# Gated cross-attention block on one core: probabilities with 24 empty columns, values in one piece, a new order on all engines

**Profile.** How to read it: one execution, slowest core, us unless ns; L and a number is a source line. 1 busy time by engine, 2 the same in 40 slices (tenths; PEclk the granted TensorE clock), 3 DMA queues, 4 the chain that set the end, 5 groups by cost and what they waited for, 6 DMA issues and landing times.

```text
span 274.6 us, 6202 instructions
## 1 busy us (share of the span) xinstructions
PE 257.6 (94%) x1911; PEld 203.4 (74%) x1915; DVE 242.3 (88%) x636; ACT 183.9 (67%) x790; POOL 140.6 (51%) x178
## 2 busy tenths in 40 slices
PE   8879699768999999999999999999999999999996
PEld 3446597555777886888888878887787878788874
DVE  1588959999999999999899899998989999999893
ACT  1417659978978977685868888776797862525421
POOL 0278633882056367653562439191855646276540
PEclk9999659999999999999999999999999999999999
DMA  5993000000000000010000000000000000000011
GB/s 119 339 372 96 1 0 2 0 5 0 2 1 2 1 2 0 1 42 0 7 14 4 20 2 0 0 23 1 23 0 21 1 21 1 19 9 31 19 41 39
DMA packets 9063, 8.82 MB, mean 32 GB/s; under 512 B 1580, under 2 KB 8519, under 8 KB 9031
## 3 DMA queue, kind: packets, MB, share of 16 engines
q1 hardware_dynamic: 7255, 7.63, 8.7%
q10 hardware_dynamic: 1776, 0.79, 1.1%
HBM read 6.33 MB, written 2.10 MB: 31 GB/s over the span
## 4 chain that ended last, share of the span: by engine, by line
PE 62%; DVE 22%; issue 5%; POOL 5%; ACT 4%; DVEq 0%; POOLq 0%
PE psT L1906 11%; PE psO L2104 8%; PE psO L2048 6%; PE psG L2079 6%; PE psG L2084 5%; PE psG L2080 5%; PE psO L2061 4%; PE psO L1993 4%; PE psS L2012 3%; ACT probs L363 3%; PE psT L1901 3%; PE psS L2016 1%; DVE negmax L874 1%; POOL rstd L1682 1%; DVE wm L808 1%
## 5 line engine op out<-in xcount | busy, mean ns | idle before, releaser
L363 ACT ACTIVATE probs<-psS,negmax 128x77 f32<-128x77 f32 x256 | 80.1, 351 | 11.7 <-DVE negmax L874 11.3
L363 ACT ACTIVATION_READ_ACCUMULATOR probs<-psS,negmax 128x1 f32 x256 | 59.2, 232 | 0.0
L2104 PE MATMUL psO<-wdT,hT 128*128 128x256 f32 x180 | 43.7, 380 | 0.0
L2079 PE MATMUL psG<-wgh,xqh 128*128 128x512 f32 (+1 forms) x96 | 41.0, 427 | 0.8 <-DVE h L980 0.7
L1747 POOL TENSOR_TENSOR ha<-hc,ha 128x704 f32<-128x704 bf16 x15 | 24.1, 1604 | 26.9 <-DVE ha L1009 26.9
L2080 PE MATMUL psG<-wgl,xqh 128*128 128x512 f32 (+1 forms) x96 | 36.0, 375 | 0.0
L2104 PEld LDWEIGHTS psO<-wdT,hT 128*128 128x128 f32 x180 | 32.4, 190 | 4.0 <-issue 0.4
L1675 POOL TENSOR_TENSOR ve<-mv,eps 128x1 f32<-128x1 f32 x32 | 9.7, 303 | 49.6 <-DVE mv L913 33.9
L389 ACT ACTIVATE pT<-psT 128x512 f32<-128x512 f32 (+1 forms) x48 | 26.1, 551 | 9.9 <-PE psT L1906 9.6
L874 DVE TENSOR_REDUCE negmax<-psS 128x8 f32<-128x616 f32 x32 | 25.3, 791 | 4.4 <-PE psS L2016 4.3
L1906 PE MATMUL psT<-ident,probs 128*128 128x128 f32 x160 | 26.6, 283 | 2.5 <-ACT probs L363 2.2
(11 more groups left out here) (126 smaller groups left out, 615.8 us busy)
## 6 DMA issues: line engine op xcount, KB each, us to landing
out_x<-X SPq DMA_DIRECT2D x16, 128.0 KB, 1.7
X<-in_x SPq DMA_DIRECT2D x2, 512.0 KB, 10.4
wraw<-in_L_ffn_w_down SPq DMA_DIRECT2D x1, 704.0 KB, 9.6
wraw<-in_L_ffn_w_gate ACTq DMA_DIRECT2D x1, 640.0 KB, 8.9
wraw<-in_L_ffn_w_up SPq DMA_DIRECT2D x1, 640.0 KB, 8.1
vblk<-in_vmask SPq DMA_DIRECT2D x2, 320.0 KB, 7.6
X<-in_x SPq DMA_DIRECT2D x4, 128.0 KB, 6.0
X<-in_x SPq DMA_DIRECT2D x2, 256.0 KB, 9.7
```

The lines of the kernel that those rows point to most:

```text
L363: ins = act.activation(probs[:, p, hd * S:(hd + 1) * S], psS[:, g % 2, k * S:(k + 1) * S], ACT.Exp, bias=negmax[:, p, hd:hd + 1], accum_ou ...
L2079: pe.matmul(o, xqh[:, p, k], wgh[:, k, at:at + w], start=(k == 0), stop=False)
L2104: ins = pe.matmul(psO[bank][:, 0:D], hT[:, n % 2, c * P:(c + 1) * P], wdT[:, c, :], start=(c == DOWN[0]), stop=(c == DOWN[-1]))
```

**Timings so far.**

- median of 3 runs: 277.19 us (275.52 to 277.41)
- the profiled execution's own time: 276.51 us
- span of its trace: 274.6 us
- granted TensorE clock, mean: 0.981
- PE busy: 257.6 us (94%)
- DVE busy: 242.3 us (88%)
- ACT busy: 183.9 us (67%)
- POOL busy: 140.6 us (51%)
- chain that ended last, by engine: PE 62%, DVE 22%, issue 5%, POOL 5%, ACT 4%

**Reference program.**

```python
# _L0_xattn_ref: queries = layernorm(x), keys = values = ctx
q, k, v = heads(queries @ Wq + bq), heads(keys @ Wk + bk), heads(values @ Wv + bv)
weights = jax.nn.softmax(jnp.einsum('bhld,bhsd->bhls', q, k) * SCALE, axis=-1)
out = merge(jnp.einsum('bhls,bhsd->bhld', weights, v)) @ Wo + bo
# reference
x = x + jnp.tanh(g_xattn[0]) * _L0_xattn_ref(_layernorm(x), ctx, ctx, ...)
# _L0_ffn_ref: fp4_linear rounds both operands with fp4_quant_dequant
h = jax.nn.silu(fp4_linear(z, w_gate)) * fp4_linear(z, w_up)
x = x + jnp.tanh(g_ffn[0]) * fp4_linear(h, w_down)      # z = _layernorm(x)
```

**Modification.** The 16 heads are laid out in two halves of five chunks (640 columns), each with 616 columns of heads and 24 empty columns that are set to zero once. A pair of heads then always touches two chunks. `values` is one call and no longer two. The lists of calls of all five engines are written in a new order with new banks; of these the diff shows the start of TensorE's list, of about 310 calls.

```diff
+def column(h):
+    return h * S if h < NH // 2 else SC * P // 2 + (h - NH // 2) * S
+
+def head_pairs(c):
+    return [t for t in range(NH // 2) if column(2 * t) < (c + 1) * P and column(2 * t) + 2 * S > c * P]
+
 def head_base(c):
-    return min(c * P // S // 2 * 2, NH - SLOTS)
-
-def head_pairs(c):
-    return range(c * P // S // 2, min((c + 1) * P, NH * S) // S // 2 + 1) if c < SC - 1 else range(NH // 2 - 1, NH // 2)
+    return min(2 * head_pairs(c)[0], NH - SLOTS)
...
     for c in range(SC):
-        r = c * P + row
         for j in range(SLOTS):
-            vmask[:, c, j, :] = ((r // S == head_base(c) + j) & (r < NH * S))[:, None]
+            r = c * P + row - column(head_base(c) + j)
+            vmask[:, c, j, :] = ((r >= 0) & (r < S))[:, None]
...
-                    ins = act.activation(probs[:, p, hd * S:(hd + 1) * S], psS[:, g % 2, k * S:(k + 1) * S],
+                    ins = act.activation(probs[:, p, column(hd):column(hd) + S], psS[:, g % 2, k * S:(k + 1) * S],
                                          ACT.Exp, bias=negmax[:, p, hd:hd + 1], accum_out=rsum[:, p, hd:hd + 1])
-                    if hd in (4 * P // S, 8 * P // S):
+                    if column(hd) < 4 * P <= column(hd) + S or column(hd) < 8 * P <= column(hd) + S:
                         ins.then_inc(s_px, 1)
...
-            dve.memset(probs[:, :, NH * S:], 0.0).then_inc(s_fill, 1)
+            dve.memset(probs[:, :, NH // 2 * S:SC * P // 2], 0.0).then_inc(s_fill, 1)
+            dve.memset(probs[:, :, column(NH - 1) + S:], 0.0).then_inc(s_fill, 1)
...
-                    hb, r = head_base(c) * HD, c * P % S
+                    hb, r = head_base(c) * HD, c % (SC // 2) * P % S
...
-            def values(n, part, bank, after=None, warm=0):
+            def values(n, bank, after=None, warm=0):
                 p = n % 2
-                if part == 0:
-                    ready(psO[bank], after, warm)
-                    if n == 0:
-                        pe.wait_ge(s_vb, B)
+                ready(psO[bank], after, warm)
+                if n == 0:
+                    pe.wait_ge(s_vb, B)
                 for c, t in VALUES:
-                    if (c >= 6) != part:
-                        continue
-                    if (c, t) == VALUES[0] or c in (4, 8) and t == head_pairs(c)[0]:
+                    if c % 4 == 0 and t == head_pairs(c)[0]:
                         done(pe, b_pTs, 3, n, c // 4 + 1)
...
-                if part == 1:
-                    ins.then_inc(b_pv, 1)
+                ins.then_inc(b_pv, 1)
...
-            context_T(0, warm=16)
-            keys_proj(1, warm=3)
+            context_T(0, warm=6)
+            keys_proj(1, warm=4)
             xn_T(0, 0, after=(s_cTs, 1), warm=14)
-            q_proj(0, 0)
-            scores(0, 0, warm=12)
-            xn_T(1, 1, after=(s_kTs, 2))
-            q_proj(1, 1)
-            values_in(0, after=(q_lo, 2))
+            q_proj(0, 0, warm=2)
+            xn_T(1, 1, after=(s_kTs, 2), warm=2)
+            values_in(1, warm=2)
+            scores(0, 0)
+            q_proj(1, 0, after=(q_lo, 2))
+            values_rows(0, 0, 1, after_v=(s_vs, 2))
+            scores(0, 1)
             probs_T(0, 0, 0, after=(q_xnTs, 1))
-            scores(0, 1)
-            values_rows(0, 0, 0, after_v=(s_vs, 2))
-            xn_T(2, 1, after=(q_xnTs, 2))
+            xn_T(2, 1, after=(q_xnTs, 2), warm=11)
+            scores(1, 0)
+            values_rows(1, 1, 0, after_v=(q_lo, 4))
             probs_T(0, 1, 0, after=(b_pTs, 1))
-            scores(1, 0)
-            values_rows(1, 1, 1, after_v=(q_lo, 4))
...
```

More of the change, by code:

```diff
@@ L588, in _ @@
[L588 to L592, removed]
+            tanh(3, 0, 1)
+            sums_out(6, 0)
+            probs_out(7, 1, 1)
+            exps(8, 0)
+            exps(8, 1)
+            probs_out(7, 2, 0)
+            h_magic(1)
+            q_rounded(9, 1)
+            probs_out(8, 0, 1)
+            tanh(3, 1, 0)
+            exps(8, 2)
+            x_hi(4, 0)
+            sums_out(7, 1)
+            tanh(3, 2, 1)
@@ new lines, in _ @@
+            weights_down(0, 0)
+            exps(8, 3)
+            weights_down(1, 0)
+            probs_out(8, 1, 1)
+            x_magic(5)
+            weights_down(2, 1)
+            h_out(0, 1, 0)
+            q_rounded(10, 1)
+            tanh(4, 0, 0)
+            h_magic(2)
+            h_out(1, 0, 1)
+            exps(9, 0)
+            tanh(4, 1, 1)
+            h_out(1, 1, 0)
+            exps(9, 1)
+            xn_out(11, 1)
+            tanh(4, 2, 0)
+            probs_out(8, 2, 0)
@@ L610, in _ @@
-            probs_out(9, 2, 0)
-            x_magic(8)
+            h_out(2, 0, 0)
+            h_magic(3)
+            tanh(5, 0, 1)
+            xn_out(12, 0)
+            sums_out(8, 1)
+            exps(10, 0)
+            probs_out(9, 0, 0)
+            exps(10, 1)
+            h_out(2, 1, 1)
+            q_rounded(11, 0)
+            x_hi(6, 1)
+            tanh(5, 1, 0)
+            x_magic(7)
+            q_rounded(12, 1)
+            xn_out(13, 0)
             exps(10, 2)
             exps(10, 3)
-            xn_out(12, 0)
@@ L615, in _ @@
-            tanh(6, 2, 1)
-            probs_out(10, 0, 1)
+            h_out(3, 0, 1)
+            h_out(3, 1, 0)
+            tanh(5, 2, 1)
+            probs_out(9, 1, 1)
+            tanh(6, 0, 0)
+            probs_out(9, 2, 0)
+            h_magic(4)
+            exps(11, 0)
+            sums_out(9, 1)
+            exps(11, 1)
+            tanh(6, 1, 1)
+            x_hi(7, 1)
+            probs_out(10, 0, 0)
+            tanh(6, 2, 0)
             probs_out(10, 1, 0)
+            exps(11, 2)
@@ new lines, in _ @@
+            tanh(7, 0, 1)
+            exps(12, 0)
+            tanh(7, 1, 0)
+            probs_out(11, 0, 1)
+            h_out(4, 0, 0)
+            exps(12, 1)
+            probs_out(11, 1, 1)
+            tanh(7, 2, 1)
+            probs_out(11, 2, 0)
+            x_magic(9)
+            x_hi(8, 1)
+            exps(12, 2)
+            h_magic(6)
+            exps(12, 3)
+            tanh(8, 0, 0)
+            probs_out(12, 0, 1)
+            h_out(4, 1, 0)
+            h_out(5, 0, 1)
+            tanh(8, 1, 1)
@@ L650, in _ @@
+            exps(13, 0)
+            exps(13, 1)
+            h_out(5, 1, 0)
+            tanh(8, 2, 0)
+            sums_out(11, 1)
+            x_hi(9, 1)
+            probs_out(12, 1, 0)
+            exps(13, 2)
+            x_magic(10)
+            xn_out(15, 1)
+            tanh(9, 0, 1)
             q_rounded(14, 1)
-            tanh(9, 0, 0)
-            probs_out(12, 0, 1)
-            probs_out(12, 1, 0)
+            exps(13, 3)
+            sums_out(12, 0)
+            probs_out(12, 2, 1)
@@ L691, in _ @@
-            tanh(11, 1, 1)
-            probs_out(14, 2, 1)
+            tanh(9, 1, 0)
+            exps(14, 0)
+            h_out(6, 0, 0)
+            exps(14, 1)
+            probs_out(13, 0, 1)
+            tanh(9, 2, 1)
+            probs_out(13, 1, 0)
+            h_out(6, 1, 1)
+            x_hi(10, 0)
+            q_rounded(15, 0)
+            exps(14, 2)
+            probs_out(13, 2, 1)
+            exps(14, 3)
+            x_magic(11)
+            tanh(10, 0, 0)
+            h_magic(8)
@@ L693, in _ @@
+            tanh(10, 1, 1)
+            sums_out(13, 0)
+            h_magic(9)
+            h_out(7, 0, 0)
+            probs_out(14, 0, 1)
+            x_hi(11, 0)
+            tanh(10, 2, 0)
             exps(15, 0)
             exps(15, 1)
-            tanh(11, 2, 0)
+            tanh(11, 0, 1)
+            sums_out(14, 0)
+            x_magic(12)
+            probs_out(14, 1, 1)
+            probs_out(14, 2, 1)
+            h_out(7, 1, 0)
+            tanh(11, 1, 0)
+            exps(15, 2)
@@ new lines, in _ @@
+            x1_sum(0, 0)
+            weights_sub(2)
+            x1_stats(0)
+            maxima(3, 0)
+            x1_mean(0)
+            sum_inv(2)
+            att_norm(1, 0)
+            weights_lo(2, 0)
+            weights_lo(3, 1)
+            x1_sum(1, 0)
+            x1_norm(0)
+            norm_q_apply(5)
+            x1_stats(1)
+            x_max(0)
+            maxima(3, 1)
+            norm_q_stats(7)
+            x1_mean(1)
+            x_scale(0)
+            norm_q_apply(6)
+            att_norm(2, 0)
@@ L1253, in _ @@
             maxima(7, 0)
+            h_max(1, 2)
+            att_norm(5, 0)
+            h_scale(1)
+            gated(2, 0, 0)
+            x_max(4)
+            hidden(2, 0, 0)
+            norm_q_stats(12)
+            sum_inv(6)
+            h_inv(1)
+            x_scale(4)
+            x1_sum(5, 0)
+            weights_sub(3)
+            maxima(7, 1)
+            gated(2, 1, 1)
+            x_lo(3, 0)
+            h_max(2, 0)
+            hidden(2, 1, 1)
+            gated(2, 2, 0)
+            x_inv(4)
@@ L1308, in _ @@
-            maxima(8, 1)
-            x_add(5)
-            att_norm(7, 0)
-            norm_q_mean(12)
-            x_sub(5)
```

(292 more changed lines are left out.)

1540 lines of the change are left out of this document (582 added, 958 removed).

**Effect.** Change in run time: -5.4%.

The changed kernel takes 261.5 us (median of 4 runs, 261.17 to 263.24), the kernel before 277.1 us beside it; the ratio is 0.946 with a 95% interval of 0.941 to 0.952. The profiled execution took 261.17 us with a span of 259.4 us.

What follows compares the result with a forecast made beforehand. TensorE was taken to bound most of the kernel, with order deciding in the first 65 us. Terms of 1.3 + 2 = 3.3 us, put at 3.5, gave 273.7 us, range 269.0 to 279.5.

Steps and rivals of the forecast that it cites:

- the values products: Probability-by-value products, all 16 tiles: seventeen per tile become sixteen, saving about 0.08 us a tile, 1.3 us in all.
- the clock at the start: From 30 to 40 us: slow clock costs at most 4.1 us; fillers ahead of the third tile's transposes recover 2 us.
- The terms: Whole kernel: 1.3 us from fewer values products plus 2 us from the new order, 3.3 us in sum.
- named small losses: Small losses elsewhere in the kernel, given no size, set against the 3.3 us sum.
- a change of order can gain little there: From 120 to 160 us: TensorE is busy throughout, so only less TensorE work shortens that part.
- half of 4.1 us: Stretch from 30 to 40 us: of at most 4.1 us lost to the slow clock, half counted as gained.
- ScalarE would become the limit: After the slow-clock stretch: ScalarE, busy 9.31 of the next ten microseconds, limits the clock gain to half of 4.1 us.
- As the middle of the kernel is TensorE's, I expect this gain to reach the end: Middle of the kernel: the 1.3 us saved on values products was expected to shorten the whole kernel.
- The way to the other side: Waits of 0.4 us in each of 16 tiles, 6.4 us, giving 280.3 us; slower by over 1%: chance 0.23.

**Why the prediction was wrong.**

The forecast was faster, by 3.5 us to 273.7 us; it was 15.6 us, to 261.5 us. The direction and both places (the values products and the clock at the start) were right, and the sizes were not. The terms made 3.3 us; that this was put at 3.5 against named small losses has no number behind it and changes nothing.

**The main cause of the outcome is that a values call lasts as long as the fullest of four column groups, not as long as its count of products.** The prediction took one call of 34 records at 1.34 us, removed 2 records, and got 0.08 us a tile, 1.3 us in all. That was the term that failed most. Each product writes to one of four groups of 32 columns of the array. A record holds its own column group for 109 ns while the other three go on. A tile in two parts had 8 and then 4 records in its fullest group and paid for start and end twice, 0.99 + 0.59 us; an unsplit one had 10, 1.27 us; the new layout in one piece has 8, 1.05 us. Over 12 split and 4 whole tiles that is 7.2 us. The group's busy time fell from 25.8 to 17.9 us, and when the old layout was put back into the new order, with every tile in two parts, the time rose from 261.5 to 269.1 us at the full clock, by 7.6. The page gave a warning that was passed over: 25.8 us over 16 tiles is 1.61 us each, well above the 1.34 us of the call that was used.

**The new order was put at 2 us: it gained over 7 us, nearly half.** With the old values in the new order the kernel took 269.1 us against 276.5. The prediction said of the middle that "a change of order can gain little there", looked for the order's gain in the clock near the start alone, and counted half of 4.1 us because ScalarE would become the limit. Nine products of zeros where TensorE waited, and nothing else, kept the clock of the kernel before and brought 3.1 us; that mechanism was right, and its size too small by a third. What was not seen at all is that VectorE's normalizations stood held behind GpSimd products, 24.1 us for the 32 instructions that take 15.1 in the changed kernel; early in the kernel such a hold of 1.6 us sat on the path from scores to exponentials. With normalizations in a form that was never held (one that also writes a sum), and nothing else changed, the kernel before took 272.4 us in the two executions whose clock fell and 269.1 in the two where it did not: 3.9 us for the holds and 3.3 for the clock. That comes near the order's gain, and in the trace of the new order with the old values the 32 normalizations take 15.2 us, two of them over 1 us, and the clock stays at 1.0. That the new order gains by just these two is still argued and not shown: it also begins earlier, with fewer fillers at the very start, which put a later call 1.3 us ahead when it was done in the old order.

**"As the middle of the kernel is TensorE's, I expect this gain to reach the end": only in the new order.** Put into the old order, the new layout and the single call brought 2.1 us of 7.2, and TensorE's full stretches got gaps: from 65 to 240 us it was busy for 169.7 us where it had been for 173.3. So about 6 of the 15.6 us come neither from the short calls alone (2.1) nor from the order alone (7.1 to 7.4), but from having both. An engine at 40.00 of 40 us beside another at 37.51 need not give back what its own work loses. VectorE, at 164.8 of those 175 us, was the suspect, but with half of each normalization left out the short values were worth 3.1 us, against an estimate of 2.5 without that. Why the new order cashes the whole gain stays open.

**The way to the other side** (values waiting for all three pieces of the probabilities, a new gap at the low clock) did not come. In the whole trace after, the values products show no idle time ahead of them, TensorE's largest wait is 3.6 us in all for the normalized attention output, in 5 waits, and the clock never fell before the end.

**What to carry to other kernels.**

Where small products go to column groups of the array, count the records of the fullest group in each call, and the calls, not the products; check the price by dividing the group's busy time by the calls before using one row of it. A saving on an engine that is full can turn into gaps (2.1 of 7.2 us came through in one order of the calls, 7.6 of 8.5 in another), so test it in the order in which it will run. On a nearly full second engine, look for instructions whose longest is several times their median, and for what GpSimd began just before them. A stretch at the low clock near the start can cost microseconds that are never regained: fillers there are cheap, and their worth can be measured alone.

**What the runs showed of the hardware.**

The granted clock fell to its lower level (1.2 GHz) in the kernel before for some 10.2 us (a mean of 0.981 over 274.6 us), but not in all executions of one and the same kernel: with normalizations that aren't held and nothing else changed, two of four kept it, and were 3.3 us quicker. It fell during a wait of 2.16 us, and in another run, with the short values too, behind ten microseconds of which TensorE was busy for 9.02 with no wait above 0.5 us. The normalization with a sum takes 0.53 us and a second record of 0.08 us, against 0.405 us for the plain one that isn't held, and was never held in 32 uses; nine plain ones of 32 took over a microsecond in the kernel before, beside GpSimd products, four of them in the first 60 us. A 128x32 product's record held its group of 32 columns for 109 ns while the other three groups went on, and each values call cost 119 to 178 ns more than its fullest group.
